# Graph attention: the one-hots of the nodes' tiles made by ScalarE in two passes instead of by VectorE in one

## The diff under test

The compare on VectorE is taken out. In its place stand two ScalarE activations over the whole of `onehotT`, in place: `Square` with the partition's number subtracted as the bias, so (place - p) squared, and `Relu` of 1 minus that, which is 1 where the place is p and 0 elsewhere. The first stands between the Relu of the item one-hots' second chunk and the scale copy, the second between the exp of the weights and their copy. A new column `below` holds the negated partition number. A tile of the earlier stages, `k_end`, is given back before attention.

```diff
@@ -141,6 +141,7 @@
         fe = sb("fe_", [1, H])
         hot = sb("hot_", [1, 2, P])
         scale = sb("scale_", [P, 2, H])
+        below = sb("below_", [P, 1])
         pQ = c.enter_context(nc.psum_tensor(f"pQ{H}", [P, QT, P], F32))
         pA = c.enter_context(nc.psum_tensor(f"pA{H}", [P, 512], F32))
         pS = c.enter_context(nc.psum_tensor(f"pS{H}", [P, 512], F32))
@@ -161,7 +162,8 @@
         tabs_in = sem("tabs_in")
         drow_in = [sem("drow_in0"), sem("drow_in1")]
         tabs_used, near_ready, near_used = sem("tabs_used"), sem("near_ready"), sem("near_used")
-        nodes_in, nodes_hot = sem("nodes_in"), sem("nodes_hot")
+        nodes_in, nodes_hot, nodes_apart = sem("nodes_in"), sem("nodes_hot"), sem("nodes_apart")
+        below_set = sem("below_set")
         blank = sem("blank")
         ad_ready, z_ready, zT_ready, loc_ready = sem("ad_ready"), sem("z_ready"), sem("zT_ready"), sem("loc_ready")
         edge_ready, cd_ready, fexp_ready, cols_ready = sem("edge_ready"), sem("cd_ready"), sem("fexp_ready"), sem("cols_ready")
@@ -358,6 +360,16 @@
                     if k % 2:
                         ins.then_inc(weighed_act, 1)
 
+            places = onehotT[:, :, :].rearrange("p k e -> p (k e)")
+
+            def nodes_off(at):
+                a.wait_ge(nodes_in, at.n * 16 + 16)
+                a.activation(places, places, ACT.Square, bias=below[:, :]).then_inc(nodes_apart, 1)
+
+            def nodes_met(at):
+                a.wait_ge(nodes_apart, at.n + 1)
+                a.activation(places, places, ACT.Relu, scale=-1.0, bias=keep["ones"][:, 0:1]).then_inc(nodes_hot, 1)
+
             def step(b, first=False, chain=True, ahead=True, after=True):
                 n, m = b.plus(1), b.plus(2)
                 if not chain:
@@ -367,11 +379,15 @@
                 a.wait_ge(cols_ready, n.n * 2 + 1)
                 a.activation(fe[:, :], fa[:, :], ACT.Exp).then_inc(fexp_ready, 1)
                 hots(n, 1)
+                if ahead:
+                    nodes_off(m)
                 a.wait_ge(cols_ready, n.n * 2 + 3)
                 a.activation(scale[:, n.par, :], psF, ACT.Copy).then_inc(scale_ready, 1)
                 a.wait_ge(zm_ready, n.n + 1)
                 a.wait_ge(w_rows, n.n + 1)
                 a.activation(wt[:, :], zm[:, :], ACT.Exp).then_inc(wt_ready, 1)
+                if ahead:
+                    nodes_met(m)
                 a.wait_ge(w_rows, n.n + 2)
                 a.activation(rows[:, n.par, :, XF:XF + H], pW[:, 0, :, :].rearrange("p h t -> p t h"),
                              ACT.Copy).then_inc(w_copied, 1)
@@ -382,6 +398,10 @@
                 hots(n, 3)
                 weigh(n, range(20, TB))
 
+            one = Batch(0, s)
+            a.wait_ge(below_set, 1)
+            nodes_off(one)
+            nodes_met(one)
             over_batches(a, s, step)
 
         @block.vector
@@ -398,12 +418,6 @@
                 v.wait_ge(ad_ready, at.n + 1)
                 v.tensor_reduce(ad[:, :, :].unsqueeze(3), pAD.rearrange("p t m h -> p t h m"),
                                 AX.X, ALU.add).then_inc(ad_summed, 1)
-
-            def node_hots(at):
-
-                v.wait_ge(nodes_in, at.n * 16 + 16)
-                v.tensor_scalar(onehotT[:, :, :], onehotT[:, :, :], keep["pidx"][:, :], None,
-                                ALU.is_equal).then_inc(nodes_hot, 1)
 
             def scores(at):
                 done = linked(at.n)
@@ -510,8 +524,6 @@
                 tiles[n.n] = node_tiles(nc, v, jrow_v, n, 0, TB)
                 carries(n)
                 sums(12, 16)
-                if ahead:
-                    node_hots(b.plus(2))
                 maxima(n)
                 sums(16, TB)
                 weight(n)
@@ -533,7 +545,7 @@
             chain(v.tensor_copy(adt[:, :, 1, :], rest))
             chain(v.tensor_tensor(rest, rest, adt[:, :, 1, :], ALU.subtract))
             chain(v.tensor_copy(adt[:, :, 2, :], rest))
-            node_hots(Batch(0, s))
+            v.tensor_scalar(below[:, :], keep["pidx"][:, :], -1.0, None, ALU.mult).then_inc(below_set, 1)
             chain(v.memset(acc[:, :, :], 0.0))
             v.wait_ge(vec, 2)
             v.wait_ge(blank, 1)
@@ -1996,7 +2008,7 @@
         sb = lambda n, sh, dt=F32: c.enter_context(nc.sbuf_tensor(n, sh, dt))
         keep = dict(ident=sb("k_ident", [P, P]), iota=sb("k_iota", [P, P], BF16), ones=sb("k_ones", [P, 16]),
                     cnt=sb("k_cnt", [P, s.NT]), base=sb("k_base", [P, s.KT]),
-                    end_i=sb("k_end", [P, s.NT], I32), pidx=sb("k_pidx", [P, 1]), nrow=sb("k_nrow", [P, P], BF16),
+                    pidx=sb("k_pidx", [P, 1]), nrow=sb("k_nrow", [P, P], BF16),
                     last=sb("k_last", [P, s.NI], BF16),
                     als=sb("k_als", [P, s.NT, H1]), ald=sb("k_ald", [P, s.NT, H1]),
                     items_in=c.enter_context(nc.semaphore("items_in")),
@@ -2005,6 +2017,7 @@
         with ExitStack() as c2:
             keep["lists"] = c2.enter_context(nc.sbuf_tensor("k_lists", [P, 3 * s.KT * P], I32))
             keep["jT"] = c2.enter_context(nc.sbuf_tensor("k_jT", [s.KT, P], I32))
+            keep["end_i"] = c2.enter_context(nc.sbuf_tensor("k_end", [P, s.NT], I32))
             edge_chains(nc, s, io, dr, keep)
             node_mlp(nc, s, io, dr, keep)
         acc = sb("acc", [P, s.NT, XF + 2 * H1])
```

## The program it belongs to

```python
def _gat_layer(x, src, dst, W, a_src, a_dst, b, heads, concat):
    n = x.shape[0]
    h = (x @ W).reshape(n, heads, -1)
    al_s = jnp.einsum('nhf,hf->nh', h, a_src)
    al_d = jnp.einsum('nhf,hf->nh', h, a_dst)
    e = jax.nn.leaky_relu(al_s[src] + al_d[dst], NEG_SLOPE)
    m = jax.lax.stop_gradient(jax.ops.segment_max(e, dst, num_segments=n))
    ex = jnp.exp(e - m[dst])
    denom = jax.ops.segment_sum(ex, dst, num_segments=n)
    alpha = ex / (denom[dst] + 1e-16)
    out = jax.ops.segment_sum(h[src] * alpha[:, :, None], dst, num_segments=n)
    out = out.reshape(n, -1) if concat else out.mean(axis=1)
    return out + b
...
h = _gat_layer(x, src, dst, W1, att_src1, att_dst1, b1, HEADS, True)
h = jax.nn.elu(h)
out = _gat_layer(h, src, dst, W2, att_src2, att_dst2, b2, 1, False)
```

## The kernel as it stood

| what | before |
|---|---|
| time, median of 3 (lowest to highest) | 7156.92 us (7154.17 to 7157.16) |
| profiled execution, its own time | 7162.62 us |
| its span | 7160.8 us |
| granted TensorE clock, mean | 0.778 |
| TensorE matmul / weight load busy | 4587.0 / 3386.5 us (64% / 47%) |
| VectorE busy | 4349.4 us (61%) |
| ScalarE busy | 2609.7 us (36%) |
| GpSimd busy | 3648.7 us (51%) |

### Profiler output for the unedited kernel

One profiled execution on the slowest core, in us unless ns is written; L12 is line 12 of the kernel. 1 busy time (PEld: TensorE's weight loads), 2 busy tenths in 40 slices (PEclk: granted clock), 3 DMA queues, 4 the chain that ended last, 5 costly groups with the idle time before them and its releaser, 6 DMA issues. The chain is left out here.

```text
span 7160.8 us, 84689 instructions
## 1 busy us (share of the span) xinstructions
PE 4587.0 (64%) x21954; PEld 3386.5 (47%) x21954; DVE 4349.4 (61%) x12539; ACT 2609.7 (36%) x7524; POOL 3648.7 (51%) x3680
## 2 busy tenths in 40 slices
PE   5666699998455555555555556466666666666662
PEld 4554588886344444444444444344444444444441
DVE  8999776665455555555555557655555555555557
ACT  6774322222344444444444445322222222222221
POOL 1332311111666666666666663566666666666661
PEclk8788799999677777777777778777777777777776
DMA  9999734332344444444344433434334334334336
GB/s 344 390 394 373 286 120 139 110 111 99 108 118 116 117 116 117 115 116 115 114 118 114 119 114 106 128 112 118 116 112 118 116 112 118 116 112 117 116 111 239
DMA packets 385023, 1065.01 MB, mean 149 GB/s; under 512 B 103715, under 2 KB 195799, under 8 KB 359655
## 3 DMA queue, kind: packets, MB, share of 16 engines
q0 software_dynamic: 168928, 459.50, 23.1%
q1 hardware_dynamic: 205782, 548.21, 21.4%
q10 hardware_dynamic: 9904, 52.57, 1.8%
HBM read 795.11 MB, written 264.87 MB: 148 GB/s over the span
## 5 line engine op out<-in xcount | busy, mean ns | idle before, releaser
L247 POOL DMA_INDIRECT rows<-table_d,idx x3328 | 3209.5, 964 | 1903.0 <-issue 888.2
L489 DVE TENSOR_TENSOR acc<-acc,pG 128x264 f32 (+1 forms) x3328 | 1412.9, 425 | 1914.5 <-remote 799.9
L290 PE MATMUL pG<-rows,onehot 128*128 128x264 f32 (+1 forms) x6656 | 2339.6, 500 | 326.9 <-issue 248.9
L290 PEld LDWEIGHTS pG<-rows,onehot 128*128 128x128 f32 x6656 | 1542.2, 248 | 922.9 <-issue 564.2
L357 ACT ACTIVATE rows<-rows 128x64 f32<-128x64 f32 (+1 forms) x4480 | 1251.7, 367 | 4.6 <-issue 0.4
L350 ACT ACTIVATE onehot<-pQ 128x1024 f32<-128x1024 f32 (+1 forms) x512 | 441.8, 863 | 2201.9 <-DMA g2b<-in_g_b 1636.7
L264 PE MATMUL pQ<-k_nrow,drow 128*128 128x128 bf16 x3328 | 326.7, 248 | 641.2 <-ACT onehot L350 640.7
L271 PE MATMUL pS<-adt,onehotT 128*128 x3328 | 295.5, 171 | 545.6 <-issue 526.9
L921 PE MATMUL pH<-hT_pre,w1h 128*128 128x256 f32 x1568 | 469.2, 465 | 183.7 <-ACT hT_pre L783 151.0
L264 PEld LDWEIGHTS pQ<-k_nrow,drow 128*128 128x128 bf16 x3328 | 250.1, 111 | 660.6 <-ACT onehot L350 651.5
L921 PEld LDWEIGHTS pH<-hT_pre,w1h 128*128 128x128 f32 x1568 | 365.7, 240 | 271.8 <-ACT hT_pre L783 167.1
(11 more groups left out here) (295 smaller groups left out, 4566.9 us busy)
## 6 DMA issues: line engine op xcount, KB each, us to landing
rows_d<-run SPq DMA_DIRECT2D x97, 1536.0 KB
onehotT<-drow_d SPq DMA_DIRECT2D x128, 832.0 KB
ea<-in_ea SPq DMA_DIRECT2D x98, 768.0 KB
rows<-table_d,idx POOLq DMA_INDIRECT x3328
pre_d<-pre ACTq DMA_DIRECT2D x49, 1024.0 KB
pre_in<-pre_d SPq DMA_DIRECT2D x49, 1024.0 KB, 5.0
hrow_c<-table_d SPq DMA_DIRECT2D x98, 256.0 KB
tab<-tab_d SPq DMA_DIRECT2D x64, 260.0 KB
```

The source lines that it names most:

```text
L247: g.indirect_dma_start(out=rows[:, at.par, k, 0:XF + H], out_offset=None, in_=table, in_offset=bass.IndirectOffsetOnAxis(ap=idx[:, at.par, ...
L290: mm = pe.matmul(pG[(k + 2 * at.par) % 4][:, 0:W], onehot[:, k, :], rows[:, at.par, k, :], start=True, stop=True)
L489: v.tensor_tensor(to, to, pG[(k + 2 * at.par) % 4][:, 0:W], ALU.add).then_inc(added, 1)
```

## On the chip

New time over old: 1.0181, so slower.

The kernel became slower: 7287.26 us (median of 8 runs, 7282.75 to 7294.97) against 7157.6 us (8 runs) of the kernel before in the same set of runs, a ratio of 1.0181 with a 95% interval of 1.017 to 1.0192. A second set of runs, taken later, gave 7298.5 against 7170.23 us, 1.017 (1.015 to 1.019).

The account below looks back on a forecast made before the run. The prediction took a chain round VectorE, TensorE and ScalarE to bound attention, with no engine full. From 7157 us it took off 28 for the compare and added 20 for late weights: 7149 us, range 7085 to 7220.

Parts of the forecast that it names:

- What bounds the kernel: In attention, a chain round VectorE, TensorE and ScalarE sets the period of about 40 us per batch; no engine is full.
- The gain: One VectorE compare of 1079 ns leaves each batch, 138 us in all; a fifth, about 28 us, comes off the path.
- The size of the passes: Two added ScalarE passes over 3328 elements, scaled from shorter passes: 3.0 to 3.4 us each, 6.0 to 6.8 a batch.
- both passes fit into ScalarE's pauses: Pauses ahead of the scale copy (3.1 us) and weights' copy (5.9 us) together hold both passes on average.
- the loss: In the second layer, with its shorter pause, the weights come 0.3 us late in each of 64 batches: 20 us back.
- The strongest way to the other side: At TensorE's higher clock, pauses are shorter than passes; weights' copy held up 1 us a batch, 96 us lost: 7225 us.
- The misread line: ScalarE's pause ahead of the weights' copy, 708.5 us over 120, taken as room for the second pass.

## Review

### Why the prediction was wrong

The prediction was 7149 us, a little faster, with 7085 to 7220 as the range; measured were 7287.26 us, 1.8% slower.

In what follows, a batch is opened by its destination sums on VectorE, moments are given in us after them, and the period is the time from one batch's sums to the next. A signal is the semaphore increment by which one engine releases another. The weights' copy on ScalarE waits for TensorE's signal that the transposes of the weights are done; the signal is called prompt if the copy starts under 1 us after the second transpose was issued.

- What bounds the kernel: a chain round VectorE, TensorE and ScalarE, no engine full. That was right, but the chain was read as made of work. In both layers it also has two stretches per batch in which signals come several us late.
- The gain: one 1.08 us compare less per batch, of which a fifth, 28 us in all, was expected to come off the path. Nothing came. The maxima begin 1.0 us earlier (at 17.0 instead of 18.0 us), but TensorE's matmul for the scale, which stands behind other sums, stays at 20.5 us in the second layer and 20.6 in the first, and exp and transposes stay within 0.2 us. The reading that TensorE stands behind the compare was right; a fifth was still too much.
- The size of the passes: 3.0 to 3.4 us each was forecast, 3059 ns measured. The two rows that it was scaled from give 3.3 to 3.4 us in proportion, so the lower end that was met did not come out of them.
- That both passes fit into ScalarE's pauses: right as far as ScalarE's time goes. The kernel before with as much idle ScalarE work added in the same places of the second layer took 7172.63 us against 7170.23, a ratio of 1.0008.
- The step that failed is the loss: "there I let the weights come 0.3 us late in each of 64 batches: 20 us back". They came 6.9 us late, at 32.5 instead of 25.6 us, and the second layer took 110 us more (2428.3 to 2538.3), of 120.6 in the whole span. The lateness was not the pass: it ended at 24.3 us on average, before the transposes were even issued (24.7). It was TensorE's signal of the transposes.
- The strongest way to the other side named the copy of the weights and the second layer, and gave 7225 us; but it let the pass itself hold up the copy where TensorE's clock is high, for 1 us. The place was right, the mechanism was not, and that its time is the nearer one is luck. The granted clock was no higher in the second layer than in the first (before: 0.72 against 0.74), and the mean hardly moved (0.778 to 0.782).
- The misread line: the pause ahead of the copy, 5.9 us on average and 9.29 us in the stretch read, with the releaser `remote`. It was taken for free time. In the stretch read the second transpose was issued at 3038.28 and the copy started at 3044.52. It was the same late signal, already there in the first layer; the question to ask was what keeps the copy waiting 6 us after its transpose is done, and whether the second layer, where the pause was 4.2 us and mostly not `remote`, could fall into the same state.

The main cause of the measured outcome: in the second layer the weights' copy lost its prompt signal from TensorE. Before the change it came under 1 us after the transposes in 45 of 60 batches (59 of 60 in a second execution), at a period of 38.37 us (38.20); after it, in none, with a mean delay of 7.8 us and a period of 40.03 us. That makes 102.5 us over 62 batches; the layer's first batch adds 7.5. The signal of the last aggregation matmuls ahead of the transposes comes late too: VectorE's sums of tiles 24 and 25, which wait for it, begin at 29.9 instead of 25.1 us, though those matmuls are issued at 24.3 instead of 24.5.

What takes the signal away is shown in part. One candidate is that the node one-hots are ready later, at 24.3 instead of 18.1 us. With no pass on ScalarE, the VectorE compare was moved between later sums and its old place filled, so that the one-hots were ready at 24.8 us: none of 60 signals was prompt, and the time was 1.0071 times that of the kernel before (1.0054 to 1.0089). With the compare just behind the maxima (ready at 19.5 us), 17 of 60 were prompt and the ratio was 1.003. So later one-hots do take prompt signals away. Earlier ones did not bring them back: with both ScalarE passes moved early (ready at 15.0 us) no signal of the second layer was prompt, at a ratio of 1.0025. The other candidate is that VectorE, rid of the compare, sums tile 16 earlier (at 18.8 instead of 19.4 us). That is not needed: with idle compares in the old place the changed kernel summed it at 19.8 us and kept its late signals (ratio 1.0052). Passes moved early and the old place filled, both at once, was not tried. I read it as a narrow balance: TensorE goes through about 20 lookups before its slow stretch begins, the transposes come right ahead of them, and a shift of about 1 us in what is around them decides on which side they fall. That reading is argued from the timelines, not shown.

Two things stay open. What makes TensorE slow and its signals late is not known. And every variant but the one with the idle ScalarE work was measured in sets of runs in which the kernel before takes 7265 or 7266 us instead of 7158. No trace of it was taken in them. Two variants that alter the second layer alone took 4785.1 and 4770.4 us outside that layer's sums; by that, an estimated 2479 to 2494 us of the kernel before's span of 7264.5 went into its second layer, against 2428.3 in the first set. So it had probably lost many of its prompt signals there itself. That makes the ratios of these variants smaller than the 1.018 of the change, and it weakens what the early passes say: they ran where the kernel before took nearly as long (7265.45 us), and what keeps signals late there without any change may have kept them late too.

### What to carry to other kernels

Before work is put into a pause of a chain, ask what ends the pause. If its releaser's own work was done long before, the pause is a late signal and not free time, and it says that another stage, where the same signal is prompt, has something to lose. An engine's pause can take new work and still the change can lose, when others wait for that work's result: test the two apart, by adding the work with nothing waiting for it and by delaying the result with nothing added. And compare a kernel with the one before in the same set of runs, and take its trace there too: here the same kernel differed by 1.5% between sets.

### What the runs showed of the hardware

- Twice in each batch TensorE's semaphore increments come several us after the matmuls that carry them. In the first stretch, alike in all kernels read, the increment of the item one-hots' first chunk (8 matmuls, issued by 5 us after the destination sums) is recorded at 14.7 to 15.0 us, and those of the next 8 matmuls and two transposes, issued up to 10 or 11 us, follow within 0.2 us. In the second, the increment of the third chunk, issued at 25.4 us before and 25.2 after in the second layer, is recorded only at about 35 us in both; TensorE issues one lookup or matmul per 1.4 to 2.1 us there, with register operations of 0.7 us between them instead of 0.046.
- ScalarE's own increments can be late too: in the kernel with both passes moved early, a pass of the first layer that ended at 3032.01 us released its successor on the same engine at 3034.40, and the gap was 1.7 to 3.4 us in all 60 batches. In the second layer it was 0.03 us. In the first, ScalarE had just run a burst of 24 activations of 64 columns in 5.83 us; in the second they are a quarter as many, of 256 columns. Whether that is the reason was not tested. In the same stretch VectorE's signals to TensorE arrived in under 0.1 us.
- The same kernel took 7157.6 and 7170.2 us in two sets of runs and 7265.45 and 7266.24 us in two others. The granted clock does not explain it (0.777 and 0.778 in the two traces, a median of 0.775 in the slower sets), and neither does the chip alone: 7170.2 and 7266.24 stand on record with the same chip number. Within a set the spread is 0.1 to 0.4%. The cause is open.
